# Reordering the ternary weight units and the first output projection between the first two batches of a fused AdaLN block

### What is the reference?

```python
def ternary_quant(w_fp32, g=64):
    w = w_fp32.astype(jnp.bfloat16)
    w_g = w.reshape(-1, g)
    scale = jnp.clip(jnp.mean(jnp.abs(w_g), axis=-1, keepdims=True), 1e-08, None)
    q = jnp.clip(jnp.round(w_g / scale), -1, 1)
    ...
h = _layernorm(x) * (1 + ca) + sa
proj = h @ w_in.T                      # q, k, v, a, g: five of 256 columns
...                                    # u = tanh(k) * v, scan in chunks of 64, gate, RMS norm of q
x = x + ga * (y @ w_out.T)
h = _layernorm(x) * (1 + cb) + sb
gate, up = split(h @ ternary_quant(w_gate_up).T)
x = x + gb * (rms_norm(silu(gate) * up) @ ternary_quant(w_proj).T)
```

### Which lines change?

On TensorE the output projection of batch 0 moves from before projection tiles 6 and 7 of batch 1 to behind them; `sum_unit(0)` moves ahead of tiles 6 and 7, the other `sum_unit` calls and `gather_scales` are spread anew, and the gathered scales go to `ring[0]` instead of `ring[1]`. `mean_unit(4)` moves ahead of the first `gate_up`, and `turn_unit(5)` behind `ln_turn2`, into `rows`, with a wait for the scales of unit 4. On ScalarE each magnitude follows its rounding at once (they are one function now), and `scale_unit(4)` moves ahead of `round_unit(5)`. On VectorE the first half of `low_parts` of batch 0 moves ahead of `key_value(1)` and the second half ahead of `hidden_powers`; `peak_of_scales` moves behind `normalise(1, 0, xn2)`; `compare` becomes part of `ternary`. Two units swap target banks. No operation is added or removed.

```diff
@@ -239,7 +239,7 @@
 
         LN_AT = 2
         TERN_AT, SUM_AT = (1, 3), (3, 5)
-        TARGET_BANKS = (rows, turn, rows, turn, rows, rows)
+        TARGET_BANKS = (rows, rows, turn, turn, rows, rows)
 
         block = ctx.enter_context(nc.Block())
 
@@ -435,8 +435,6 @@
                 act.wait_ge(wraw_ps, u + 1)
                 for k in range(2):
                     act.activation(w_bf[u][:, k * S:(k + 1) * S], banks[k][:, :], ACT.Copy).then_inc(wbf_ok, 1)
-
-            def magnitude(u):
                 act.wait_ge(wbf_ok, 2 * u + 2)
                 act.activation(wmag[u], w_bf[u], ACT.Abs, scale=2.0).then_inc(wmag_ok, 1)
 
@@ -531,8 +529,8 @@
             def ffn(f, b=None, following=None, first=False):
                 for m in range(NH):
                     silu(f, m)
-                    if first and m < 2:
-                        scale_unit(4 + m, turn)
+                    if first and m == 0:
+                        scale_unit(5, turn)
                     if first and m in SUM_AT:
                         store_unit(4 + SUM_AT.index(m))
                     if m >= 1:
@@ -562,22 +560,18 @@
                 evacuate(0, n)
                 if n == 3:
                     round_unit(0, rows)
-                    magnitude(0)
                 elif n == 6:
                     round_unit(1, rows)
-                    magnitude(1)
             scale_unit(0, ring[2:4])
             scale_unit(1, turn)
             query_ms(0)
             modulate1(1)
             mod_rows(2)
             round_unit(2, ring[0:2])
-            magnitude(2)
             scale_unit(2, rows)
             act.wait_ge(wout_ps, 1)
             act.activation(woutT[:, :, :].rearrange("p c m -> p (c m)"), ring[2][:, :], ACT.Copy, scale=0.5).then_inc(woutT_ok, 1)
             round_unit(3, turn)
-            magnitude(3)
             take_projection_scales(1)
             query_widen(0)
             for n in range(4):
@@ -586,24 +580,24 @@
             for n in range(4, 6):
                 evacuate(1, n)
             store_unit(0)
+            for n in range(6, 8):
+                evacuate(1, n)
             store_unit(1)
-            for n in range(6, 9):
+            store_unit(2)
+            for n in range(8, NM):
                 evacuate(1, n)
-            store_unit(2)
-            evacuate(1, 9)
-            store_unit(3)
             act.wait_ge(gc_ok, 2)
             act.wait_ge(peaks_ps, 2)
             round_unit(4, rows)
+            store_unit(3)
             act.wait_ge(cols_ok, 2 + NC)
             act.activation(now_f[:, 0:2 * NC], cols_f[:, 0, 0:2 * NC], ACT.Copy).then_inc(nowf_first, 1)
             act.wait_ge(nowf_first, 1)
             act.wait_ge(t2_ps, 1)
             for h in range(NC):
                 modulate_half(h, h2, h2_hi, now_f, h2_act)
-            round_unit(5, ring[2:4])
-            magnitude(4)
-            magnitude(5)
+            scale_unit(4, rows)
+            round_unit(5, rows)
             act.wait_ge(cols_ok, 2 + NC + 1)
             act.activation(now_f[:, 2 * NC:], cols_f[:, 0, 2 * NC:], ACT.Copy).then_inc(nowf_ok, 1)
             act.wait_ge(nowf_ok, 1)
@@ -970,7 +959,7 @@
             def peak_of_scales():
 
                 dve.wait_ge(scales_ps, 1)
-                dve.tensor_reduce(w_peak[:, :], ring[1][:, 0:64], AX.X, ALU.max).then_inc(wpk_ok, 1)
+                dve.tensor_reduce(w_peak[:, :], ring[0][:, 0:64], AX.X, ALU.max).then_inc(wpk_ok, 1)
 
             recurrence_prefix(0)
             dve.wait_ge(x_in[1], 16)
@@ -979,15 +968,12 @@
             for h in range(NC):
                 gate_half(0, h)
             normalise(0, 1, xn1)
-            compare(0)
             query_seed(0)
             ternary(0)
-            compare(1)
             ternary(1)
             low_parts(1, h1, h1_hi, h1_lo, h1_act, h1_ok)
             dve.wait_ge(mod_ok, 3)
             modulation_peaks(1)
-            compare(2)
             ternary(2)
             modulation_powers(1)
             for h in range(NC):
@@ -998,18 +984,18 @@
             dve.wait_ge(woutT_ok, 1)
             gate_weights(0)
             combine(0)
-            compare(3)
             ternary(3)
             first_residual(0)
             second_ln(0)
-            peak_of_scales()
             recurrence_prefix(1, range(1))
             normalise(1, 0, xn2)
+            peak_of_scales()
             recurrence_prefix(1, range(1, NC))
             scale_peak()
+            low_parts(0, h2, h2_hi, h2_lo, h2_act, h2_ok, range(1))
             key_value(1)
+            low_parts(0, h2, h2_hi, h2_lo, h2_act, h2_ok, range(1, NC))
             hidden_powers()
-            low_parts(0, h2, h2_hi, h2_lo, h2_act, h2_ok)
             for h in range(NC):
                 memory_scan(1, h)
             for b in range(2, B):
@@ -1242,7 +1228,7 @@
                 for u in range(4):
                     for j in range(8):
                         at = (u * 8 + j) * 2
-                        mm = pe.matmul(ring[1][:, at:at + 2], wscale[u][:, j * P:(j + 1) * P], ident16[:, 0:P:GROUP],
+                        mm = pe.matmul(ring[0][:, at:at + 2], wscale[u][:, j * P:(j + 1) * P], ident16[:, 0:P:GROUP],
                                        start=True, stop=True)
                 mm.then_inc(scales_ps, 1)
 
@@ -1317,45 +1303,40 @@
             for n in range(4, 6):
                 pe.wait_ge(proj_read, NM + n - 3)
                 project_tile(1, n)
-            pe.wait_ge(proj_read, NM + 4)
-            output_projection(0)
             pe.wait_ge(wscale_ok, 4)
             sum_unit(0)
-            sum_unit(1)
             for n in range(6, 8):
                 pe.wait_ge(proj_read, NM + n - 3)
-                pe.wait_ge(x1_ok, n - 5)
                 project_tile(1, n)
-            pe.wait_ge(proj_read, NM + 6)
+            pe.wait_ge(wT_ok, 1)
+            sum_unit(1)
+            pe.wait_ge(proj_read, NM + 8)
+            output_projection(0)
+            sum_unit(2)
+            for n in range(8, NM):
+                project_tile(1, n)
+            pe.wait_ge(wT_ok, 2)
+            turn_unit(4, rows)
+            pe.wait_ge(wT_ok, 3)
+            sum_unit(3)
+            pe.wait_ge(proj_read, NM + NM)
             gather_scales()
-            project_tile(1, 8)
-            pe.wait_ge(wT_ok, 1)
-            sum_unit(2)
-            pe.wait_ge(wpk_ok, 1)
-            project_tile(1, 9)
-            pe.wait_ge(wT_ok, 2)
-            sum_unit(3)
-            pe.wait_ge(wT_ok, 3)
-            turn_unit(4, rows)
-            pe.wait_ge(proj_read, NM + 8)
-            turn_unit(5, ring[2:4])
-            pe.wait_ge(proj_read, NM + NM)
-            pe.transpose(ring[1][0:1, 128:256], w_peak[:, :], ident[:, :]).then_inc(wpk_ps, 1)
             pe.wait_ge(wT_ok, 4)
             ln_turn2(0)
+            pe.wait_ge(wpk_ok, 1)
+            pe.transpose(ring[1][0:1, 128:256], w_peak[:, :], ident[:, :]).then_inc(wpk_ps, 1)
+            mean_unit(4, rows)
+            pe.wait_ge(wscale_ok, 5)
+            turn_unit(5, rows)
             pe.wait_ge(wpk_ok, 2)
             pe.matmul(ring[1][:, 256:257], ones[0:1, :], w_peak1[:, :], start=True, stop=True).then_inc(wpk_ps, 1)
-            pe.wait_ge(wbf_ok, 12)
             for m in range(NH):
                 if m == 1:
                     pe.wait_ge(wpk_ok, 3)
                 gate_up(0, m, 1)
                 if m == 0:
-                    mean_unit(4, turn)
+                    mean_unit(5, turn)
                     query_sums(1)
-                elif m == 1:
-                    pe.wait_ge(wscale_ok, 5)
-                    mean_unit(5, turn)
                 elif m in SUM_AT:
                     if m == SUM_AT[0]:
                         pe.wait_ge(qms_ok, 2)
```

More of the change, by code:

```diff
@@ L884, in _, with ternary @@
                 win_low(j)
-            def compare(u):
-                mag, scl = wmag[u], wscale[u]
+            def ternary(u):
+                w, mag, scl = w_bf[u], wmag[u], wscale[u]
                 dve.wait_ge(wscale_ok, u + 1)
@@ L891, in compare @@
                 link(dve.tensor_tensor(mag, mag, scl, ALU.is_gt))
-            def ternary(u):
-                w, mag, scl = w_bf[u], wmag[u], wscale[u]
                 link(dve.tensor_tensor(mag, mag, scl, ALU.mult))
@@ L917, in ffn_tiles @@
                     if first and m in TERN_AT:
-                        compare(4 + TERN_AT.index(m))
                         ternary(4 + TERN_AT.index(m))
```

### What does the profiler show before the change?

One profiled execution on the slowest core, in us unless ns is written; L12 is line 12 of the kernel. 1 busy time (PEld: TensorE's weight loads), 2 busy tenths in 40 slices (PEclk: granted clock), 3 DMA queues, 4 the chain that ended last, 5 costly groups with the idle time before them and its releaser, 6 DMA issues.

```text
span 426.4 us, 7034 instructions
## 1 busy us (share of the span) xinstructions
PE 393.4 (92%) x2372; PEld 246.7 (58%) x2377; DVE 364.6 (86%) x814; ACT 230.6 (54%) x392; POOL 115.2 (27%) x164
## 2 busy tenths in 40 slices
PE   1888789686999999999999999999999999999996
PEld 0545455342875568555955486547755685557656
DVE  3979997879888998799888988899879967898874
ACT  1669856865428652676348732865176525770460
POOL 2041830061050504033130504060404231241300
PEclk9899999899999999999999999999999999999999
DMA  7993020000010000100010001000100001000001
GB/s 262 363 354 107 1 101 0 2 1 0 2 51 1 0 2 2 49 0 0 0 49 0 0 0 49 0 0 0 48 1 0 0 0 50 0 2 2 27 24 49
DMA packets 13553, 17.02 MB, mean 40 GB/s; under 512 B 456, under 2 KB 12256, under 8 KB 13280
## 3 DMA queue, kind: packets, MB, share of 16 engines
q1 hardware_dynamic: 13536, 16.80, 11.8%
HBM read 12.59 MB, written 4.21 MB: 39 GB/s over the span
## 4 chain that ended last, share of the span: by engine, by line
PE 66%; DVE 23%; issue 7%; DMA 1%; ACT 1%; POOL 1%; POOLq 0%; DVEq 0%; SPq 0%; ACTq 0%
PE ring L1122 20%; PE ring L1181 18%; PE rows L1197 8%; PE ring L1164 6%; PE ring L1190 5%; DVE hidden_all L818 3%; PE turn L1102 3%; PE rows L1144 3%; DVE wraw L811 2%; DMA recur<-in_L_attn_w_in_dram 1%; DVE stats L684 1%; DVE wout_ga L793 1%; DVE xn L707 1%; DVE ffn_g L837 1%; DVE row_peak L673 1%
## 5 line engine op out<-in xcount | busy, mean ns | idle before, releaser
L1181 PE MATMUL ring<-ffn_in,wguT 128*128 128x512 f16 x512 | 115.3, 382 | 6.7 <-DVE ffn_in L715 4.2
L1181 PEld LDWEIGHTS ring<-ffn_in,wguT 128*128 128x128 bf16 x512 | 49.9, 99 | 67.3 <-issue 7.1
L1122 PE MATMUL ring<-h_hi,win_hi 128*128 128x512 f16 x160 | 60.6, 379 | 1.7 <-issue 1.7
L1122 PE MATMUL ring<-h_hi,win_lo 128*128 128x512 f16 x160 | 60.6, 379 | 0.0
L1122 PE MATMUL ring<-h_lo,win_hi 128*128 128x512 f16 x160 | 60.6, 379 | 0.0
L1197 PE MATMUL rows<-wprojT,hidden_all 128*128 128x256 bf16 x480 | 56.4, 273 | 3.1 <-DVE hidden_all L818 3.0
L522 ACT ACTIVATE wraw<-ring,now_f 128x512 f32<-128x512 f32 x64 | 43.9, 686 | 25.6 <-PE ring L1181 25.6
L811 DVE SCALAR_TENSOR_TENSOR wraw<-ring,now_f,wraw 128x512 f32<-128x512 f32 x64 | 47.4, 741 | 7.2 <-PE ring L1181 6.5
L1197 PEld LDWEIGHTS rows<-wprojT,hidden_all 128*128 128x128 f16 x480 | 46.3, 98 | 10.5 <-DVE hidden_all L818 5.3
L818 DVE TENSOR_TENSOR hidden_all<-wraw,hidden_all 128x512 f16<-128x512 f32 x64 | 45.5, 711 | 0.2
L528 ACT ACTIVATE hidden_all<-wraw 128x512 f16<-128x512 f32 x64 | 39.9, 623 | 4.6 <-DVE wraw L811 4.6
(11 more groups left out here) (198 smaller groups left out, 677.8 us busy)
## 6 DMA issues: line engine op xcount, KB each, us to landing
x_all<-in_L_attn_x_dram SPq DMA_DIRECT2D x8, 512.0 KB, 10.6
out_dram<-x_all SPq DMA_DIRECT2D x7, 512.0 KB, 2.9
wraw<-in_L_ffn_w_gate_up_dram SPq DMA_DIRECT2D x1, 2048.0 KB, 14.4
gates<-gate_rows_dram SPq DMA_DIRECT2D x2, 1024.0 KB, 4.7
ffn_in<-in_L_wmod_dram SPq DMA_DIRECT2D x3, 512.0 KB, 8.7
recur<-in_L_attn_w_in_dram SPq DMA_DIRECT2D x1, 1280.0 KB, 6.2
wraw<-in_L_ffn_w_proj_dram SPq DMA_DIRECT2D x1, 1024.0 KB, 10.2
wprojT<-in_L_attn_w_out_dram SPq DMA_DIRECT2D x1, 256.0 KB, 10.1
```

What stands on the lines that cost most here:

```text
L1122: mm = pe.matmul(ring[n % 4][:, :], w, r[:, h, :], start=(k == 0), stop=(k == 5))
L1181: mm = pe.matmul(ring[2 * ((m + 1) % 2) + which][:, :], wguT[:, h, at:at + P], r[:, h, :], start=(k == 0), stop=(k == 3))
```

### How long did it take before?

| what | value |
|---|---|
| time, median of 3 (lowest to highest) | 429.09 us (428.16 to 432.49) |
| the profiled execution's own time | 428.16 us |
| its span in the trace | 426.4 us |
| TensorE busy | 393.4 us, 92% |
| VectorE busy | 364.6 us, 86% |
| ScalarE busy | 230.6 us, 54% |
| GpSimd busy | 115.2 us, 27% |
| mean granted TensorE clock | 0.992 |

### What was expected?

The path before the loop was to set the shift, VectorE the pace from the second pair on. First `gate_up` 1.2 us later, up to 1.5 back: likeliest +0.5, from 429.09 to 429.6 us, range 427.6 to 431.4.

### Faster or slower?

Change in run time: +0.56%.

The changed kernel took 431.82 us (median of 22 runs, 430.11 to 435.0), the kernel before 428.48 us in the same sessions (median of 22 runs, 428.04 to 433.04 and one at 479.62 us). The ratio is 1.0056, with a 95% interval from 1.0036 to 1.0077: slower by about 2.4 us, well under 1% but clear of no difference. The profiled execution took 432.51 us, with a span of 430.4 us.

A forecast was written before the change was run, and what follows sets the result against it.

The forecast's parts named there:

- the sum: Shift of the second `gate_up`, taken as the shift of the whole: 0 to +1.3 us, likeliest +0.5.
- The change acts only between about 60 and 90 us: Before the loop, from batch 0's output projection to the first `gate_up`: nothing removed, work shifted to fill TensorE's 4.19 us idle.
- The later output projection, absorbed by slack on VectorE: Projection starts at about 65.1 instead of 61.19; with 7.8 us between residual and normalisation rows, normalisation moves only 72.62 to 74.0.
- Transposes later for a store, then scales and transposes ahead of the first `gate_up`, together 1.2 us later: Layernorm transposes at 77.1 instead of 76.21; unit 4's scales (1.1 us), eight transposes (0.9 us); first `gate_up` 82.9, not 81.74.
- the strongest way to slower: First `gate_up` stays slow and transposes wait still longer for unit 3's store: adds about 2.5 us, giving 431.6 us.
- Part of that comes back, up to 1.5 us: First `gate_up` (3.35 us against the second's 1.89) may run faster after a hole of about 3.4 us instead of 4.19.
- From the second pair on, the shift of that point is the shift of the whole: From the second `gate_up` (87.0 to 88.3 us) VectorE sets the pace with unchanged work, so its shift is the whole's.

### Why the prediction came out as it did

The forecast was a time within 1% of before, most likely 0.5 us slower, with 0 to 1.3 us as the bounds of the sum. The measured ratio of 1.0056 is within 1% and on the slower side, but the cost is 1.95 us at equal clock (2.4 us by the ratio), four times the likeliest value and above the sum's upper bound. The measured median of 431.82 us lies just above the stated range, which ended at 431.4.

**The main cause.** The larger part, about 1.5 us, comes from the new handling of units 4 and 5 of the weights. Between the modulation and the first `gate_up` (the first pair of the feed-forward) there is now the scaling of unit 4 and then the transposing of unit 5, and the magnitude of unit 4 stands ahead of the store of unit 3, for which the layernorm's transposes wait. The smaller part comes from merging the comparison of the weights into one function: it put the query's seed ahead of the first weight unit on VectorE, which then stood 1.05 us for the mean squares of the query, with 1.1 us of ready work behind. Putting the seed back alone brought 430.26 us down to 429.65, putting the handling of units 4 and 5 back alone to 428.82, and both to 428.04 us, where the kernel before takes 428.31 us (all at a mean granted clock of 0.991 or more; two to six executions each for the partly undone kernels). The seed put first in the kernel before cost 0.97 us. How the 1.5 us divide among the scaling, the transposing and the magnitude was not tried. Of the changed kernel two executions were profiled, a first one at a mean clock of 0.983 and one at 0.992; both are used below.

**"The change acts only between about 60 and 90 us": wrong, and the step that failed.** The prediction did not look at the call that stood between the first two and the last three of the merged operations. In the kernel before, the first two ran at 41.87 to 43.0 us, exactly while the seed's input was still being made; in the changed kernel the seed runs first, at 43.04 after a wait of 1.05 us, and all behind it on VectorE came later. With the seed first in the kernel before, the block mean of unit 3 on TensorE waited 1.02 us for VectorE instead of about 0.4 us and started 1.0 us later, and so did the output projection and the first `gate_up`. The step is worth 0.6 us (undone) to 1.0 us (done alone) of the time. Of that, 0.3 to 0.6 us lie in the traced span; the other 0.3 to 0.4 us lie outside it, where the time is 1.68 to 1.81 us in every kernel with the seed behind two operations of unit 0 and 2.05 to 2.19 us in every kernel with the seed first, and no run shows why. That less than 1.0 us reaches the end of the span fits the profiles in which the clock fell at 43 to 54 us: there the seed's place moved the block mean by 0.06 us only.

**The later output projection, absorbed by slack on VectorE: right in the outcome, with other changes beside it.** With the projection still late but the two parts above undone, the kernel was level with before (428.04 against 428.31 us at equal clock; ratio of all executions 1.0002, 0.9972 to 1.0032). In the order of before, the late projection with both of the first sums ahead of the tiles cost about 1.8 us, and there the first `gate_up` waits 4.63 us for low halves that stand behind `key_value` and `hidden_powers`. The likely payer for the late projection is the split of the low halves, which the prediction did not name; no run took the split alone out, and the spread of the sums differs between the two kernels too.

**Transposes later for a store, then scales and transposes ahead of the first `gate_up`, together 1.2 us later: right in mechanism, and the total in part by luck.** The transposes of the second layernorm waited 1.82 us for the store of unit 3. Those of unit 5 waited 3.37 us for the scales of unit 4. Counted from the block mean of unit 3, so that what lies ahead drops out, the first `gate_up` came 1.2 us later in the changed kernel at a mean clock of 0.992, and 1.9 us later in the first profile, where unit 5's transposes were slow. But the terms were not as forecast: the normalisation came 1.0 us later (forecast 1.4), the transposes of the layernorm 0.3 us later (forecast 0.9), the modulation ended 0.4 us later (forecast 0.7), and from there to the first `gate_up` it took 2.46 us (forecast 2.1). The path named as the strongest way to slower, at 431.6 us, had a slow first `gate_up`, which happened, and transposes that wait still longer than forecast, which did not; that its time lies near the measured median is luck.

**"Part of that comes back, up to 1.5 us": the second step that failed.** The idea was that a shorter hole would let the first `gate_up` run at full speed. The wait just ahead of the moved transposes was 3.37 us, less than the 4.19 us of before, but with the 1.82 us ahead of the layernorm's transposes TensorE waited 5.19 us in this stretch. The eight matmuls took 3.44 us in the execution at a mean clock of 0.992, against 3.35 before, and the granted clock over 82 to 91 us was 0.81 against 0.85. In the first profile they took 2.73 us, but the unit's eight transposes ahead were slow (1.65 us, where 1.04 is usual at full clock), so that the gain of 0.6 us was lost again. Measured from the block mean of unit 3 to the second `gate_up`, the stretch grew from 29.5 to 30.8 us in both profiled executions of the changed kernel, and with units 4 and 5 as before it was 29.5 and 29.4 us. So 1.3 us stayed, the upper bound of the sum, and nothing came back. (With the seed alone put back it was 32.3 us, in an execution whose clock was 0.65 over 82 to 91 us.) The Trainium skill, in the page "TensorE: Matmul & The Clock Gate", section "Wait — 56ns, not 53.3ns?", gives matmuls of 512 columns a start-to-start time of about 426.7 ns at the lower level and 215.7 ns at the higher; the traces agree, with 8 in 3.35 us (0.42 us each) in the first `gate_up` of before and 12 in 2.59 us (0.216 us each) in the projection tiles.

**From the second pair on, the shift of that point is the shift of the whole: right.** The second `gate_up` moved by 3.94 us in the profiled execution and the span by 4.0 us. From that point to the end it took 339.3 to 339.4 us in seven of the eight profiled executions; in the eighth, the kernel before with the seed first, the clock was still at 0.78 over 91 to 100 us and it took 341.0 us. The reason given, that VectorE sets the pace, holds for the first stretch only: VectorE was busy 8.78 of 9 us at 91 to 100 us in the kernel before, but from 150 to 200 us it was busy 44.83 of 50 us and TensorE 49.50.

**The clock between 43 and 54 us** is the main reason why the first profile of the changed kernel was 4.0 us longer in span than that of the kernel before, where the profile at a mean clock of 0.992 was 1.7 us longer: it was 0.69 over this stretch, and the block mean of unit 3 came 2.7 us late. With both parts undone another execution had 0.69 there as well, and the block mean was late by the same within 0.1 us. The record speaks against an effect of the change: over 51 and 58 executions the mean granted clock was 0.9855 and 0.9858, and kernels which differ elsewhere showed a low stretch at that place in some profiled executions and not in others. The same page of the Trainium skill, "TensorE: Matmul & The Clock Gate", section "Part 1: The HAM clock gate", says that what governs the throttle does not reset when a kernel starts, so that the moment of the first rise varies by about half a microsecond from run to run. The executions here agree that the moment varies, and by much more: a low stretch lay at 10 to 20 us in one profile of the changed kernel and not in another. What in a given execution decides where the stretch falls was not tried.

### What carries over to other kernels?

When two calls on one engine are merged, look at what was called between them: an operation whose input is not ready yet, moved ahead of ready work, delays what stands behind it, here by 1.05 us of wait for 0.6 to 1.0 us of the kernel's time. When work is moved into a hole of TensorE, ask which other engine must finish for it and whether the next step of the path waits behind it; a hole of 4.19 us was filled so that its end moved out. Where single executions differ by more than the effect, compare them at equal granted clock: here that made a 1.95 us effect plain among executions that spread over 5 us. And where two delays lie on different engines, do not add them up: with the clock at 0.69 a wait that cost 1.0 us at full clock cost 0.06 us.

### What did the runs show of the hardware?

The granted clock falls for short stretches even where TensorE's holes are short: in the changed kernel the matmuls turned slow within the transposes that start at 43.3 us, with 1.07 us as the longest hole in the ten microseconds ahead. Time and mean granted clock go together over executions of one kernel, though not step by step: in the first sessions of the changed kernel 0.991 to 0.992 goes with 430.11 to 430.5 us, 0.987 with 431.0 to 431.1, 0.982 to 0.985 with 431.65 to 432.5, 0.980 with 431.99 to 432.08 and 0.975 to 0.976 with 434.1 to 435.0. A straight line through all executions gives 2.5 us for each 0.01 of mean clock in both kernels (245 us and 249 us for a whole unit), and at 0.992 it leaves 428.22 us before and 430.06 us after, 1.84 us apart. The time of an execution is longer than its span from the first to the last instruction by an amount that is steady within one kernel (within 0.13 us) and differs between kernels of the same operations in another order: 1.68 to 1.81 us in four of them and 2.05 to 2.19 us in three.
